# Two attentions and a quantised feed-forward on eight cores: queries and keys of the second attention projected turned, new orders, and a chained multiplication on GpSimd

## The edit

1. **Second attention turned.** `project` now has the weights as lhsT, 128 columns at a time, and the input as rhs: 16 matmuls of 128 columns a job in place of 4 of 512, and the result is [channel, token]. `turn_rotated`, `turned` and their copies go. ScalarE copies the result with its two halves of partitions exchanged (`swapped`), GpSimd multiplies that by the sine, VectorE multiplies the PSUM bank by the cosine (`cosine`) and adds (`rotated`) straight into the keys or the query slot. The rotary tables are stored turned; the norm's factor and the mask are now a row, turned by TensorE and multiplied into the query table (`query_table`). The key jobs' terms lie in an output slot (WO[2]), so its load waits for `qr_ready`. Queries rotate through three PSUM banks, not two.
2. **Chained multiplications.** Each of the first three multiplications of `piece_back` is followed by a wait for its own end.
3. **New orders** on every engine, and piece 7 multiplied back by VectorE as piece 8 is (`scaled_back`).
4. **Gathers in flight.** At most three down gathers and two turned gathers at a time, by waits on their own semaphores; the waits for quads go.
5. **SP.** The load of wq0 waits for ctx; each quarter of wv1 comes one quad later; the query loads wait for the last hidden gather.
6. **Scales and scores.** Magnitudes are scaled by 1/7 on ScalarE and held at 1e-8 in `magnitudes`, so `piece_scale` goes; the queries of the first attention are negated and scaled when copied, so one minimum replaces maximum and negation.
7. **Residuals.** TensorE adds X by a matmul with the identity into the bank of the down product and into that of the second attention's output; VectorE takes statistics and the centred value from PSUM, in halves. The last product, scaling and store are in halves.
8. **Fillers.** `window_idle`: 16 idle matmuls after the first gathered set, and 2 at four other places.

```diff
@@ sync
+                sp.wait_ge(S["ctx_loaded"], 16)
                 sp.dma_start(wq0, t["wq0"]).then_inc(S["wq0_loaded"], 16)
...
+                    if n == 2:
+                        sp.wait_ge(S["qr_ready"], 2)
                     sp.dma_start(by_k(WO[n % WO_SLOTS][:]), t["wo1"][n]).then_inc(wo_loaded[n], 16)
...
+                sp.wait_ge(h_gathered[0], 16 * KC)
                 sp.wait_ge(S["qp_psum"], 2)
                 load_query(0)
@@ gpsimd
                     for r in range(QB):
-                        last = pool.tensor_tensor(weights_of(n)[:, r], weights_of(n)[:, r], SCL[0:rows, n % NS, 0:w], ALU.mult)
-                    last.then_inc(S["piece_back"], 1)
+                        part = pool.tensor_tensor(weights_of(n)[:, r], weights_of(n)[:, r], SCL[0:rows, n % NS, 0:w], ALU.mult)
+                        if r < QB - 1:
+                            rounding(part)
+                    part.then_inc(S["piece_back"], 1)
@@ tensor
-                        product(psQ(job), lambda k: CT[:, k], lambda k: wk1[:, k, job * D:(job + 1) * D], KC).then_inc(S["qp_psum"], 1)
-                        return
...
+                    for j in range(J1):
+                        last = product(psQ(job)[:, j * P:(j + 1) * P], lambda k: w[:, k, j * P:(j + 1) * P], lambda k: x[:, k], KC)
+                    last.then_inc(S["qp_psum"], 1)
...
                 scores1(0)
                 project(4)
-                turn_rotated(3)
@@ scalar
+                def swapped(job):
+                    act.wait_ge(S["qp_psum"], job + 1)
                     if job >= 2:
+                        act.wait_ge(S["t2_ready"], job - 1)
+                    act.activation(QS[job % 2][0:HALF], psQ(job)[HALF:E1], ACT.Copy)
+                    act.activation(QS[job % 2][HALF:E1], psQ(job)[0:HALF], ACT.Copy).then_inc(S["qs_ready"], 1)
@@ vector
+                def rotated(job):
+
+                    out = K1[:, 4 * job:4 * job + 4].rearrange("p a b -> p (a b)") if key_job(job) else QT1[job % 2]
+                    dve.wait_ge(S["t1_ready"], job + 1)
                     dve.wait_ge(S["t2_ready"], job + 1)
+                    if job >= 4:
+                        dve.wait_ge(S["sc_psum"], job - 3)
+                    dve.tensor_tensor(out, T1_of(job), T2_of(job), ALU.add).then_inc(S["qr_ready"], 1)
```

More of the change, by code:

```diff
@@ L173, in program @@
         QS = [TH[:, u] for u in range(2)]
-        T1, T2 = [PR[:, u] for u in range(2)], [PT[:, u] for u in range(2)]
         QT1 = [SCL[:, u] for u in range(2)]
@@ L194, in program @@
         X1 = sb("x1", [P, KC, P])
+        key_terms, query_terms = slot_of(WO[2], 0), weights0[:].rearrange("p a b -> p (a b)")
+        T1, T2 = ([(key_terms if job < 2 else query_terms)[:, (2 * i + job % 2) * D:(2 * i + job % 2 + 1) * D] for job in range(4)] for i in range(2))
+        T1_of, T2_of = (lambda job: T1[min(job, 2 + job % 2)]), (lambda job: T2[min(job, 2 + job % 2)])
         names = (
@@ L451, in _ @@
                 gather_hidden(6)
+                sine(0)
                 gather_hidden(5)
@@ L457, in _ @@
                 gather_hidden(0)
-                piece_back(7)
+                sine(1)
                 rounded_hidden()
-                pool.wait_ge(S["ht_psum"], len(sets))
-                cosine(0)
-                cosine(1)
                 deviation(2)
-                cosine(2)
-                cosine(3)
+                sine(2)
+                sine(3)
                 masked(0)
-                cosine(4)
+                sine(4)
                 for s in range(G1):
@@ L472, in _ @@
                     if s + 5 < JOBS:
-                        cosine(s + 5)
+                        sine(s + 5)
                 deviation(3)
@@ L810, in _ @@
                 turn_hidden(0)
+                window_idle(2)
                 down(0)
-                turn_rotated(0)
-                turn_rotated(1)
+                window_idle(2)
                 keep_clock(BANK(0), IDLE_BY_NORM)
-                pe.wait_ge(S["xh_ready"], 3)
-                pe.wait_ge(S["qt1_ready"], 2)
-                turn(BANK(6), lambda k: xh[:, k * P:(k + 1) * P], KC, P).then_inc(S["xt_psum"], 1)
-                pe.wait_ge(S["x1t_ready"], 1)
+                pe.wait_ge(S["t1_ready"], 2)
+                for half in range(2):
+                    pe.wait_ge(S["xh_ready"], 3 + half)
+                    turn(BANK(6 + half), lambda k: xh[:, (2 * half + k) * P:(2 * half + k + 1) * P], 2, P).then_inc(S["xt_psum"], 1)
+                pe.wait_ge(S["row_ready"], 1)
+                pe.transpose(BANK(3)[:, 0:P], row[:].broadcast_to([P, P]), ident[:]).then_inc(S["row_psum"], 1)
+                pe.wait_ge(S["x1_ready"], 1)
+                pe.matmul(psY, ident[:], X[:], start=True, stop=False)
+                pe.wait_ge(S["x1t_ready"], 2)
                 pe.wait_ge(S["v1_ones"], 1)
@@ L861, in piece_sizes @@
                     else:
-                        act.wait_ge(down_loaded[down_set(n)], 16 * QB)
+                        for u in range(IN_FLIGHT):
+                            act.wait_ge(down_loaded[u], 16 * len(range(u, (n - N_UP + 1) * QB, IN_FLIGHT)))
                     if k:
                         act.wait_ge(S["mags_done"], k)
-                    act.activation(sizes[0:rows, :, 0:w], weights_of(n), ACT.Abs).then_inc(S["sizes_ready"], 1)
+                    act.activation(sizes[0:rows, :, 0:w], weights_of(n), ACT.Abs, scale=1.0 / INT4_MAX).then_inc(S["sizes_ready"], 1)
                 def piece_wide(n):
@@ L1026, in _ @@
                 take_hidden(0)
-                turned(0)
-                turned(1)
-                take(X1[:], by_k(BANK(6)), "xt_psum", 2, "x1t_ready")
-                features(2)
-                features(3)
-                turned(2)
+                for half in range(2):
+                    take(X1[:, 2 * half:2 * half + 2], BANK(6 + half)[:, 0:2 * P].rearrange("p (k n) -> p k n", k=2), "xt_psum", 2 + half, "x1t_ready")
+                swapped(2)
+                swapped(3)
                 def weights1(s):
@@ L1055, in _ @@
                     take(A1[s % 2][:], psAT, "an_psum", s + 1, "a1_ready")
-                take(XT[:], by_k(BANK(6)), "xt_psum", 3, "xt_ready")
+                for half in range(2):
+                    take(XT[:, 2 * half:2 * half + 2], BANK(6 + half)[:, 0:2 * P].rearrange("p (k n) -> p k n", k=2), "xt_psum", 4 + half, "xt_ready")
             @block.vector
```

434 lines of the change are left out of this document (212 added, 222 removed).

## What the kernel has to compute

```python
x = x + cross_attention0(LN(x), ctx)   # 32 heads of 16, 8 key heads; softmax(q k / 4) v; Wq, Wk, Wv, Wo
x = x + ffn0(LN(x))                    # below
x = x + cross_attention1(LN(x), ctx)   # 32 heads of 128, 8 key heads; rotary q and k, 30*tanh(l/30), mask
x = x + ffn1(LN(x))                    # one 512 x 512 product, weight unpacked from int4, plus bias
# ffn0, I = 1376:
A, g   = quant_act(x, ri_in)           # permuted columns, blocks of 16 rounded to fp8, last 128 twice
gate   = A @ int4_blocks(w_gate).T * g;  up = A @ int4_blocks(w_up).T * g
h      = silu(gate) * up
Am, gm = quant_act(h, ri_mid);           y = Am @ int4_blocks(w_down).T * gm
# int4_blocks: per 16 columns s = max(max|w|/7, 1e-8);  round(clip(w/s, -8, 7)) * s
# rotary: x*cos(phase) + rotate_half(x)*sin(phase), the phase by token and by channel
```

## Where the time went without the edit

| | us |
|---|---|
| median of 3 runs | 268.15 (265.39 to 268.95) |
| the profiled execution | 268.49 |
| its slowest core, core 3, first to last instruction | 266.1 |
| the other cores' spans | 257.4 to 263.5 |
| busy, core 3: TensorE, weight load, VectorE, ScalarE, GpSimd | 214.5, 134.5, 144.4, 96.1, 104.7 |

### One profiled run, no edit

How to read it: one execution, slowest core, us unless ns; L and a number is a source line. 1 busy time by engine, 2 the same in 40 slices (tenths; PEclk the granted TensorE clock), 3 DMA queues, 4 the chain that set the end, 5 groups by cost and what they waited for, 6 DMA issues and landing times.

```text
span 266.1 us, 2691 instructions; the slowest of 8 cores (257.4 to 266.1 us)
## 1 busy us (share of the span) xinstructions
PE 214.5 (81%) x944; PEld 134.5 (51%) x944; DVE 144.4 (54%) x229; ACT 96.1 (36%) x143; POOL 104.7 (39%) x104
## 2 busy tenths in 40 slices
PE   5589969939997599798121589888889999999864
PEld 2485757638643599774111233443355545556431
DVE  3004955694989958689459995316344235321141
ACT  2046965456840648363400000213342323233100
POOL 4522673840763086408786260114432311311010
PEclk9599985868999799999855556999999999999999
DMA  6999697854003801100830195199940441340001
GB/s 180 300 292 327 206 259 199 203 145 158 0 1 39 318 0 42 39 0 30 307 107 10 62 344 227 21 269 250 360 207 20 158 159 25 133 160 0 0 0 39
DMA packets 9292, 37.20 MB, mean 140 GB/s; under 512 B 1360, under 2 KB 3424, under 8 KB 6848
## 3 DMA queue, kind: packets, MB, share of 16 engines
q1 hardware_dynamic: 6464, 26.43, 30.2%
q0 software_dynamic: 2816, 10.62, 14.0%
HBM read 36.06 MB, written 0.98 MB: 139 GB/s over the span
## 4 chain that ended last, share of the span: by engine, by line
PE 63%; DVE 22%; issue 7%; ACT 4%; DMA 3%; SPq 0%; ACTq 0%; DVEq 0%
PE ps L486 31%; PE ps L725 7%; PE ps L481 6%; PE ps L492 4%; DVE piece_small L1112 3%; DMA wkv<-in_wkv 3%; PE ps L595 3%; PE ps L553 3%; PE ps L603 3%; DVE act_area L1175 3%; PE ps L528 2%; PE ps L567 2%; DVE down_area L1123 2%; DVE piece_small L1117 2%; ACT piece_wide L872 2%
## 5 line engine op out<-in xcount | busy, mean ns | idle before, releaser
L334 POOL TENSOR_TENSOR up_area<-up_area,SCL 128x512 f32<-128x512 f32 (+1 forms) x24 | 27.7, 1184 | 24.6 <-ACT up_area L884 13.5
L486 PE MATMUL ps<-wo,a 128*128 128x512 f32 x64 | 28.9, 595 | 0.8 <-ACT a L853 0.8
L486 PE MATMUL ps<-AT,up_area 128*128 128x128 f32 x176 | 22.0, 287 | 1.3 <-ACT V L853 1.3
L352 POOL TENSOR_TENSOR AT<-wkv,maskT 128x512 f32<-128x512 f32 x8 | 10.1, 1266 | 31.9 <-ACT wkv L1041 26.6
L486 PEld LDWEIGHTS ps<-AT,up_area 128*128 128x128 f32 x176 | 21.5, 203 | 1.4 <-issue 1.4
L1207 DVE RECIPROCAL sums<-ps 128x4 f32<-128x4 f32 x8 | 1.5, 182 | 37.3 <-PE ps L603 37.3
L492 PE MATMUL ps<-idle 128*128 128x512 bf16 x56 | 17.3, 444 | 3.9 <-issue 2.2
L725 PE MATMUL ps<-down_area,AT 128*128 128x512 f32 (+1 forms) x24 | 17.3, 890 | 2.2 <-issue 2.2
L486 PEld LDWEIGHTS ps<-wo,a 128*128 128x128 f32 x64 | 11.5, 190 | 12.6 <-issue 12.5
L1137 DVE TENSOR_REDUCE mx<-ps 128x4 f32<-128x512 f32 x8 | 5.4, 681 | 23.0 <-PE ps L553 18.5
L344 POOL TENSOR_TENSOR weights<-attn_tokens,rope_q 128x512 f32<-128x512 f32 x8 | 10.8, 1355 | 17.9 <-ACT attn_tokens L908 17.9
(11 more groups left out here) (169 smaller groups left out, 448.9 us busy)
## 6 DMA issues: line engine op xcount, KB each, us to landing
wo<-in_wo SPq DMA_DIRECT2D x8, 1024.0 KB, 6.1
attn_area<-in_wq SPq DMA_DIRECT2D x5, 1024.0 KB, 15.8
wq<-in_wq SPq DMA_DIRECT2D x4, 1024.0 KB, 12.3
wv_area<-in_wv SPq DMA_DIRECT2D x4, 512.0 KB
attn_area<-in_wk SPq DMA_DIRECT2D x1, 2048.0 KB, 8.3
attn_area<-in_wo SPq DMA_DIRECT2D x1, 1024.0 KB, 4.8
wkv<-in_wkv SPq DMA_DIRECT2D x1, 512.0 KB, 7.9
h_transposed<-weights SPq DMA_DIRECT2D x2, 256.0 KB, 2.3
```

Source lines behind the costliest of these rows:

```text
L334: last = pool.tensor_tensor(weights_of(n)[:, r], weights_of(n)[:, r], SCL[0:rows, n % NS, 0:w], ALU.mult)
L352: pool.tensor_tensor(PM[s % 2].rearrange("p (j q) -> p j q", q=P), E[s % 2].rearrange("p (j q) -> p j q", q=P), maskT[:].unsqueeze(1).broa ...
L486: last = pe.matmul(out, lhs(k), rhs(k), start=first and k == 0, stop=final and k == n - 1)
```

## Timing with the edit

Run time went down by 7.2%.

The changed kernel takes 248.49 us (median of 4 runs, 246.77 to 266.07), the kernel before beside it 267.25 (265.39 to 268.95): 0.928 of it, with a 95% interval of 0.918 to 0.938. That is faster by 7%, and 9.5 us slower than the 239.0 predicted; the range of 231 to 250 holds it, the forecast's own range of 233 to 245 does not. The profiled execution took 248.44 us.

The account below looks back on a forecast made before the run. The bounding chain was taken to be TensorE almost throughout the second attention, hopping between engines before it. Stage gains of 2.5 + 7.5 + 2.0 + 6.5 + 4.0 + 0 + 5.0 + 2.0 = 29.5 of 268.5 gave 239.0 us, range 231 to 250.

Parts of the forecast that it names:

- The lock: VectorE instructions of 5.5 us beside GpSimd's four unchained multiplications; chaining them cuts these to between 0.2 and 1.5 us.
- rival 1: The 5.5 us hang on GpSimd's gather ahead of the multiplications, not on lacking waits; about 245 us, chance 0.08.
- Start: Start to first scores: wq0 waits for ctx, so wkv lands near 6.5 us; -2.5 us (0 to -3.5).
- First attention: First scores to attention end, 47.8 us: stall, lower clock and small links go; -7.5 us (0 to -11), to 40.3.
- rival 3: First attention gains nothing, since ScalarE's sizes ahead of the copies cost what the lock gave; 246.5 us, chance 0.1.
- Attention end to gate products: VectorE's chain of moments, maxima and rounding, 23.2 us, gets shorter; -2.0 us (-1 to -2.5).
- Gate and up: Gate and up products to the hidden maximum, 39.1 us: pieces earlier, spreads moved behind; -6.5 us (-4 to -8).
- Hidden maximum to end of down: 41.3 us: lock gives back 5.0, gathered rows come in time, VectorE gets new work; -4.0 us (-1 to -8).
- Queues: Reordered loads on SP and gathers on GpSimd make TensorE wait for nothing new; 0 us.
- rival 5: Second attention, its matmuls now short and many, falls to the lower clock; slower, up to 313 us, chance 0.02.
- Rival 2: Each chained GpSimd multiplication still stops VectorE for one operation, 8 us over seven pieces; 247 us, chance 0.05.
- Rival 4: Filler matmuls hold TensorE's clock through the down products; 232 us, chance 0.12.

Follow-up runs that it names:

- chain alone: The kernel before with only the waits between the four multiplications of a piece put in; 264.68 us beside 269.78 for the kernel before.

## Review

### Why the prediction was partly right

- **The total** is inside the stated range by its width. Of 29.5 us forecast 19.5 came: the first attention is short by 6.6, the stretch to the end of down by 3.1 and the start by 1.7, and the gate stage made up for 2.0. By the prediction's own signs it was wrong in the first attention ("stayed at 47": 46.9) and at the gate products (76 to 80: 86.3) and the end of down (145 to 149: 157.3).
- **The lock, half right.** Waits between the multiplications do end the long hold (chain alone: none above 2.3 us). **Wrong:** "it waited for one operation, not for what followed" was put down to the waits alone. The unchained pieces with no gather ahead let VectorE in after one operation too, so the gather of rival 1 belongs to the reason. **Wrong as well:** that the 5.0 us ahead of the down product come back by the chain; with the chain alone 0.9 of them did (core 3, the first set from its first row to its last: 11.9 us, before 12.8). And the changed kernel does not live on the chain: the chain was costed at 0.4 us a piece against the whole lock, without asking whether the locked instructions still stand beside a piece. They don't.
- **Start, mis-sized.** wkv landed in 6.7 us on core 2, near the 6.5 said, but that is 1.2 less than 7.9 and no 2.5; measured -0.8. And 7.89 was one of the two longest of eight cores, whose mean was 7.2.
- **First attention, the step that failed.** The forecast was 40.3 from a hand layout of 38 "with full clock and no stall". Core 4 shows both: 38.1 us at the full clock, with 3.9 us of idle time already in it. The other cores take up to 8 us more, at the lower clock for part of the way. That is rival 3, given 0.1, and its price came true (-0.9 for the stage). Its mechanism is half of it: the order costs some 4.6 us at the full clock (38.1 against 33.5), and the rest is a clock loss that it did not price. How much of the 4.6 is ScalarE's sizes ahead of the copies, and how much VectorE's magnitudes, no run separates. The layout had assumed the clock that the order has to earn.
- **Attention end to gate products:** -1.9 for -2.0.
- **Gate and up, mis-sized low:** -8.5 for -6.5, inside its -4 to -8 by all but 0.5. The 1.5 us left for collisions on VectorE did not show; TensorE is busy end to end.
- **Hidden maximum to end of down, the wait named wrongly:** -0.9 for -4.0. From the maximum to the first down product are 21.4 us (138.36 - 116.92), before 21.1 (150.13 - 129.0). VectorE's part went much as laid out: the first set starts 8.1 us after the maximum (8.0 said) and is ready 17.5 after it (before 19.3), with 1.7 us of a new, smaller lock by a sine in it. The step that failed is "so the rows are there in time". TensorE's 5.62 us were put down to two query loads in flight. Now no query load is issued before 135.68, and TensorE still waits 4.84: the gathers themselves take GpSimd from 117.89 to 132.61. In the kernel before the first of them was issued 3.3 us ahead of the maximum,

```profile
125.69 0.96 POOL L321 DMA_INDIRECT weights<-h_transposed,idx  x1
```

now 1.0 us behind it, as the maximum comes earlier by more than piece 6's return on GpSimd, which stands ahead of the gathers; and a sine of 1.30 us stands among them.
- **Queues, statistics, second attention, end:** as forecast. An iteration takes 9.20 us (198.54 - 189.34) and scores stand without a wait behind the projection. The cover of 3.6 us for the turned queries held, and the clock stayed at 2.4 GHz in the second attention, so rival 5 is out.
- **Rival 2** (small locks): in the changed kernel present, one of 1.97 us, small in sum; in the old order with the chain it took back most of the lock ahead of the down product. **Rival 4** (fillers hold the clock): its mechanism is right, its amount needs enough of them. As changed they gave 0.6 to 0.8 us, with the gaps covered three products at 3.70. The Trainium skill, "TensorE: Matmul & The Clock Gate", Part 1, has "activity releases the throttle"; the runs agree.

The Trainium skill, "SBUF — State Buffer", section "SBUF: two separate sides", calls the port pair that VectorE and GpSimd share an "exclusive lock", which whichever starts first gets "for the whole instruction". The traces agree where GpSimd's run has no gather directly ahead or its operations wait for one another: VectorE's TENSOR_SCALARs and TENSOR_TENSORs of more than one column with all inputs in SBUF were held until the multiplication in progress ended, and those with an input in PSUM ran on (so did reductions and reciprocals from SBUF). By that rule a wait would end after one multiplication of 1.23 us; measured are up to 5.54 in the earlier trace rows and 3.19 beside two sines, so behind a gather the hold spans the whole run of operations that don't wait, and the measurement decides.

### What to carry to other kernels

When a lock or stall is to be removed, look whether other edits of the same change already take its victims away, and test each alone. Breaking a long hold into short ones helps an engine that meets it once, and hardly one that brings a row of instructions. An order worked out at the full clock hides its worst risk, a clock that some cores lose (up to 8 us of the attention here, on seven cores of eight), so compare cores for the same stretch. Filler matmuls pay when they cover the whole gap, and hardly when they cover half of it.

### What had not been expected

- Idle times of 0.7 to 2.0 us between 27 and 40 us were followed by TensorE at 1.2 GHz for some 5 to 14 us between 41 and 55 on seven of eight cores of the changed kernel (granted clock 0.51 to 0.81), and the same program ran there at 1.00 on the eighth.
- Directly behind a gather, GpSimd's unchained run holds a small instruction of VectorE to its end: 1.97 us beside one sine, 3.19 beside two, 5.54 beside a piece. With no gather ahead the same run let it in after one operation, 0.86 us.
- Fillers in TensorE's idle times of 4.84, 1.67 and 0.69 us took the down products from 7.20, 5.38 and 3.71 us to 3.70 each.
